# VectorE places the first query group and half of the first key group of a two-layer transformer kernel, and the step list gets other costs

**Trace summary.** One profiled execution on the slowest core, in us unless ns is written; L12 is line 12 of the kernel. 1 busy time (PEld: TensorE's weight loads), 2 busy tenths in 40 slices (PEclk: granted clock), 3 DMA queues, 4 the chain that ended last, 5 costly groups with the idle time before them and its releaser, 6 DMA issues. The chain is left out here.

```text
span 425.2 us, 6863 instructions; the slowest of 8 cores (419.6 to 425.2 us)
## 1 busy us (share of the span) xinstructions
PE 384.2 (90%) x2646; PEld 265.1 (62%) x2646; DVE 244.2 (57%) x470; ACT 190.3 (45%) x345; POOL 58.4 (14%) x48
## 2 busy tenths in 40 slices
PE   0497989999999999999987839999999999999987
PEld 0386878876545545445476725776777786776664
DVE  3949996689868768740267763545536334233431
ACT  1333660356766777666432712653345254231121
POOL 0334405500000000000020623042013000000000
PEclk9998998999999999999998987999999999999999
DMA  7905735103033212008223353505214135012581
GB/s 199 321 19 150 241 79 154 52 2 77 19 62 74 54 27 76 3 3 253 103 72 136 103 183 99 141 18 141 64 49 119 44 99 186 0 39 74 180 262 54
DMA packets 18008, 42.84 MB, mean 101 GB/s; under 512 B 4636, under 2 KB 7468, under 8 KB 17720
## 3 DMA queue, kind: packets, MB, share of 16 engines
q1 hardware_dynamic: 17976, 42.41, 33.3%
HBM read 33.09 MB, written 4.33 MB: 88 GB/s over the span
## 5 line engine op out<-in xcount | busy, mean ns | idle before, releaser
L876 DVE TENSOR_REDUCE b_maxes<-bank 128x2 f32<-128x1024 f32 (+2 forms) x96 | 87.0, 952 | 21.7 <-PE bank L931 13.9
L847 ACT ACTIVATE work<-bank 128x512 f32<-128x512 f32 x125 | 69.0, 596 | 40.1 <-PE bank L931 30.7
L1033 PE MATMUL bank<-work,v_all 128*32 128x512 f32 (+3 forms) x336 | 40.2, 495 | 0.0
L1757 DVE CUSTOM_DVE_ANT_0 work<-bank,work 128x1024 f32<-128x1024 f32 x16 | 19.5, 1220 | 22.0 <-PE bank L1919 14.6
L1813 POOL TENSOR_TENSOR d_wk_lo<-wk_raw,spare 128x1024 fp32r<-128x1024 f32 x4 | 9.6, 2400 | 160.0 <-DVE acc L268 135.6
L1849 PE MATMUL bank<-xT_hi,spare 128*128 128x512 f32 x64 | 27.2, 425 | 2.5 <-DVE xT_lo L1508 2.5
L1623 ACT COPY heads<-bank 128x512 f32<-128x512 f32 x16 | 9.4, 586 | 41.6 <-PE bank L1928 41.6
L1883 PE MATMUL bank<-work,xqT 128*128 128x384 f32 (+1 forms) x80 | 25.9, 466 | 1.5 <-DVE work L1703 1.5
L1009 PE MATMUL bank<-xT_hi,xT_lo 50*128 50x512 f32 (+3 forms) x120 | 25.6, 426 | 0.2 <-ACT work L847 0.2
L1849 PE MATMUL bank<-xT_hi,d_wk_lo 128*128 128x512 f32 x64 | 25.8, 403 | 0.0
L1849 PE MATMUL bank<-xT_lo,spare 128*128 128x512 f32 x64 | 25.7, 401 | 0.0
(11 more groups left out here) (194 smaller groups left out, 798.1 us busy)
## 6 DMA issues: line engine op xcount, KB each, us to landing
work<-in_gu SPq DMA_DIRECT2D x8, 768.0 KB, 4.4
work<-in_down SPq DMA_DIRECT2D x8, 384.0 KB, 3.2
wk_raw<-in_w_k SPq DMA_DIRECT2D x4, 512.0 KB, 4.4
work<-in_w_q SPq DMA_DIRECT2D x4, 512.0 KB, 9.2
work<-in_w_v SPq DMA_DIRECT2D x4, 512.0 KB, 3.6
v_all<-x SPq DMA_DIRECT2D x32, 64.0 KB, 2.2
work<-x SPq DMA_DIRECT2D x32, 64.0 KB, 2.3
work<-in_w_o SPq DMA_DIRECT2D x4, 512.0 KB, 3.5
```

What stands on the lines that cost most here:

```text
L847: nc.scalar.activation(probs(head, n), bank[:, E_BANK + t % 3, :], ACT.Exp, scale=SCALE0).then_inc(exped, 1)
L876: last = nc.vector.tensor_reduce(maxes[:, p % 2, c, :, i], bank[:, first:first + 2, col:col + w], AX_X, ALU.max, negate=True)
L1033: last = nc.tensor.matmul(bank[32 * h:32 * h + 32, values_bank(g, c), first - c * CH:end - c * CH], v_all[:, j, g * GH + h, :], src, start ...
L1757: nc.vector.tensor_tensor_reduce(probs[:, h % NPROBS, :], bank[:, S_BANK:S_BANK + NC, :] .rearrange("p b t -> p (b t)"), mask, -1.0, 3.0e3 ...
```

**Old kernel.**

| what | before |
|---|---|
| median of 3 runs | 426.46 us (426.22 to 426.67) |
| the profiled execution's own time | 427.15 us |
| its span on the slowest core | 425.2 us |
| spans of the 8 cores | 419.6 to 425.2 us |
| TensorE matmul busy | 384.2 us (90%) |
| VectorE busy | 244.2 us (57%) |
| ScalarE busy | 190.3 us (45%) |
| GpSimd busy | 58.4 us (14%) |
| TensorE in the chain that ended last | 42% of the span |
| TensorE busy from 230 to 240 us, from 240 to 260 us | 10.00 us of 10, 10.22 us of 20 |
| mean granted TensorE clock from 220 to 230, 230 to 240, 240 to 260 us | 0.83, 1.00, 0.83 |

**Computes.**

```python
def _L1_attn_ref(x, wq_sem, wk_sem, wq_geo, wk_geo, wv, wo, gate_logit):
    H, DS, DG, DV = (16, 64, 64, 128)
    ...
    qs = (x @ wq_sem).reshape(b, sl, H, DS)
    ksem = (x @ wk_sem).reshape(b, sl, H, DS)
    qg = _rope((x @ wq_geo).reshape(b, sl, H, DG))
    kg = _rope((x @ wk_geo).reshape(b, sl, H, DG))
    v = (x @ wv).reshape(b, sl, H, DV)
    ...
    scores = g * sem_scores + (1.0 - g) * geo_scores
    scores = jnp.where(causal[None, None], scores, NEG_INF)
    attn = jax.nn.softmax(scores, axis=-1)
    out = jnp.einsum('bhqk,bkhd->bqhd', attn, v).reshape(b, sl, H * DV)
    return out @ wo

def _moe_forward(...):
    routing_weights = jax.nn.softmax(router_logits.astype(jnp.float32), axis=-1)
    topk_w, topk_idx = jax.lax.top_k(routing_weights, TOP_K)
    topk_w = topk_w / (jnp.sum(topk_w, axis=-1, keepdims=True) + 1e-20)
    ...
    # 32 experts, each h = silu(gate) * up, acc + w_e * (h @ dn_w.T), and one shared expert

xn = _layernorm(x, axis=-1)
x = x + _L1_attn_ref(xn, ...) + _L1_ffn_ref(xn, ...)
```

**Change tried.** VectorE writes the rotated queries of group 0 straight to their rows (eight sums of 32 rows x 128 in place of two of 128 x 128 and eight transfers), and copies the rotated keys of group 0, second half, from `rot` to their rows (eight copies of 32 x 512 in place of eight transfers). All other `MK` and `MQ` stay transfers. The sums of the queries become a step of their own, `QS`. The route is cut in two: three steps for the shared expert's gate stay first, the other steps come after the scores of head 3. The second split of key weights on GpSimd comes after the rotation of keys (0, 1). `T 0` stands after two of the four joins, and keys (0, 1) before `Q 0`. In the simulation that makes the lists, transfers get longer durations (`MK` 7.0, `MQ` 6.5, weight loads 4.0 to 5.5) and hold their queue longer, and TensorE's steps need their weights loaded; so the lists of all engines can differ to the end of the kernel.

```diff
--- before.py
+++ after.py
@@ -77,6 +77,7 @@
 HIDDEN_WIDTH = [SW] * SHG + [GW] * NEG
 L1_BANKS = 5
 NPROBS = 2
+KEYS_BY_VECTOR, QUERIES_BY_VECTOR = {(0, 1)}, {0}
 RING_NAME = {"Q": "w_q1", "WV": "w_v1", "WO": "w_o1"}
 RING_ORDER = [("w_q1", g) for g in range(G1)] + [(n, g) for g in range(G1) for n in ("w_v1", "w_o1")]
 assert NQ == P and HG * DV == CH and 2 * DS == P and SH % (SHG * P) == 0
@@ -1162,6 +1163,9 @@
     done, free, orders, pending, uses = {}, {}, {}, [], []
     bank_free = {n: 0.0 for n in range(L1_BANKS)}
 
+    def mover(g, c):
+        return "dve" if (g, c) in KEYS_BY_VECTOR else "sp"
+
     def mu(w):
         return 2 * KT * w * 4 / 2400
 
@@ -1175,6 +1179,17 @@
         return cost[s[0]]
 
     def pe_needs(s):
+
+        n = s[0]
+        if n in RING_NAME and (at := RING_ORDER.index((RING_NAME[n], s[1]))) >= Layer1.NRING:
+            loaded = [("sp", ("load_ring", at - Layer1.NRING))]
+        elif n in ("MU", "DN") and s[1] >= 2:
+            loaded = [("sp", ("load_gu" if n == "MU" else "load_down", s[1] - 2))]
+        else:
+            loaded = []
+        return loaded + data_needs(s)
+
+    def data_needs(s):
 
         n = s[0]
         if n in ("KS", "KR"):
@@ -1190,7 +1205,7 @@
         if n == "S":
             h = s[1]
             g = h // HG
-            need = [("sp", ("MQ", g)), ("act", ("Q", g))] + [("sp", ("MK", g, c)) for c in range(NC)]
+            need = [("dve", ("QS", g)) if g in QUERIES_BY_VECTOR else ("sp", ("MQ", g))] + [(mover(g, c), ("MK", g, c)) for c in range(NC)]
             need += [("act", ("KS", g, c)) for c in range(NC)]
             return need + ([("dve", ("S", h - 1))] if h else [])
         if n in ("TA", "TB"):
@@ -1214,17 +1229,21 @@
             k = s[1] * NC + s[2] - 1
             return [("pool", ("KR", k // NC, k % NC))] if k >= 0 else [("dve", ("T", NC - 1))]
         if (e, n) == ("pool", "KR"):
-            return [("sp", ("MK", s[1] - 1, s[2]))] if s[1] else [("sp", ("own", 0))] if s[2] else []
-        if (e, n) == ("pool", "W") and s[1] == 0:
-            return [("dve", ("norm", 0))]
-        if (e, n) == ("dve", "Q") and s[1] >= 2:
+            return [(mover(s[1] - 1, s[2]), ("MK", s[1] - 1, s[2]))] if s[1] else [("sp", ("own", 0))] if s[2] else []
+        if (e, n) == ("pool", "W") and s[1] <= 1:
+            return [("pool", ("KR", 0, 1)) if s[1] else ("dve", ("norm", 0))]
+        if s == ("route", 1):
+            return [("dve", ("S", 3))]
+        if (e, n) == ("dve", "Q") and s[1] >= 1:
+            return [("dve", ("QS", s[1] - 1))]
+        if (e, n) == ("dve", "QS") and s[1] >= 2 and s[1] - 2 not in QUERIES_BY_VECTOR:
             return [("sp", ("MQ", s[1] - 2))]
         if (e, n) == ("sp", "MK") and s[1] >= 2:
             return [("pe", ("S", (s[1] - 1) * HG - 1))]
         if (e, n) == ("act", "MU") and s[1] >= 1:
             return [("dve", ("G", s[1] - 1))]
         if (e, n) == ("dve", "G"):
-            return [("dve", ("route", 0))] + ([("pe", ("HT", s[1] - 2))] if s[1] >= 2 else [])
+            return [("dve", ("route", 0 if s[1] < SHG else 1))] + ([("pe", ("HT", s[1] - 2))] if s[1] >= 2 else [])
         if (e, n) == ("dve", "S") and s[1] >= NPROBS:
             return [("pe", ("TB", s[1] - NPROBS))]
         if (e, n) in (("act", "TA"), ("dve", "TB")) and s[1] >= 2 * HG:
@@ -1256,11 +1275,14 @@
                 out.append(split(s[1] + 2))
             return out
         if n == "KR":
-            return [[("dve", s, 2.4, (0, 1)), ("pool", s, 2.6, ()), ("sp", ("MK",) + s[1:], 2.6, ())]]
+            return [[("dve", s, 2.4, (0, 1)), ("pool", s, 2.6, ()), 
+                     (mover(*s[1:]), ("MK",) + s[1:], 3.5 if s[1:] in KEYS_BY_VECTOR else 7.0, ())]]
         if n == "Q":
-            return [[("act", s, 1.5, ()), ("dve", s, 1.9, (0,)), ("sp", ("MQ", s[1]), 2.4, ())]]
+            if s[1] in QUERIES_BY_VECTOR:
+                return [[("act", s, 1.5, ()), ("dve", s, 1.2, (0,)), ("dve", ("QS", s[1]), 2.8, ())]]
+            return [[("act", s, 1.5, ()), ("dve", s, 1.2, (0,)), ("dve", ("QS", s[1]), 0.7, ()), ("sp", ("MQ", s[1]), 6.5, ())]]
         if n == "R":
-            return [[("dve", s, 0.6, (0,)), ("act", s, 0.5, ()), ("dve", ("route", 0), 4.5, ())]]
+            return [[("dve", s, 0.6, (0,)), ("act", s, 0.5, ()), ("dve", ("route", 0), 0.7, ()), ("dve", ("route", 1), 4.5, ())]]
         if n == "MU":
             return [[("act", s, 0.5, ()), ("dve", ("G", s[1]), 1.5, (0, 1))]]
         if n == "HT":
@@ -1302,7 +1324,7 @@
             e, s, dur, freed = entry[2][0]
             orders.setdefault(e, []).append(s)
             done[e, s] = at + dur
-            free[e] = at + ((0.6 if s[0] in ("MK", "MQ") else 0.1) if e == "sp" else dur)
+            free[e] = at + ((5.2 if s[0] in ("MK", "MQ") else 0.4) if e == "sp" else dur)
             for part in freed:
                 bank_free[entry[3][part]] = at + dur
             start(entry[2][1:], at + dur + LAT, entry[3])
@@ -1318,9 +1340,9 @@
     wishes = [s for h in range(H1) for s in ([("S", h)] + ([("TA", h - 1), ("TB", h - 1)] if h else []))]
     wishes += [("TA", H1 - 1), ("TB", H1 - 1)]
     keys = [[("KR", g, 0), ("KR", g, 1), ("KS", g, 0), ("KS", g, 1)] for g in range(G1)]
-    join = [("join", j) for j in range(TPC, NT)] + [("T", 0)]
+    join = [("join", TPC), ("join", TPC + 1), ("T", 0)] + [("join", j) for j in range(TPC + 2, NT)]
     turns = [("T", 1)]
-    first = join + [keys[0][0], keys[0][2], ("Q", 0), keys[0][1], keys[0][3], ("R", 0)]
+    first = join + [keys[0][0], keys[0][2], keys[0][1], ("Q", 0), keys[0][3], ("R", 0)]
     tails = [(n, g) for g in range(G1) for n in ("PX", "WV", "WO")]
     ups, downs = [("MU", m) for m in range(NM)], [(n, m) for m in range(NM) for n in ("HT", "DN")]
 
@@ -1371,11 +1393,11 @@
         for chain in followers(s):
             start(chain, now + LAT, banks)
         if s[0] in ("Q", "WV", "WO"):
-            start([("sp", ("load_ring", RING_ORDER.index((RING_NAME[s[0]], s[1]))), 0.0, ())], now + LAT, ())
+            start([("sp", ("load_ring", RING_ORDER.index((RING_NAME[s[0]], s[1]))), 4.0, ())], now + LAT, ())
         elif s[0] == "MU":
-            start([("sp", ("load_gu", s[1]), 0.0, ())], now + LAT, ())
+            start([("sp", ("load_gu", s[1]), 5.5, ())], now + LAT, ())
         elif s[0] == "DN":
-            start([("sp", ("load_down", s[1]), 0.0, ())], now + LAT, ())
+            start([("sp", ("load_down", s[1]), 4.0, ())], now + LAT, ())
     settle(1e8)
     assert not pending
     return orders, {use: n for n, use in enumerate(uses)}
@@ -1442,6 +1464,7 @@
     OUT_BANK, S_BANK, RING_BANK = 0, 1, 3
     PLAN, USE = layer1_plan()
     MOVES = 2 * HG * 16
+    Q_SUMS = [2 * sum(1 for n in range(g + 1) if n not in QUERIES_BY_VECTOR) for g in range(G1)]
 
     def place(step, part=0):
         return bank[:, RING_BANK + USE[step, part] % L1_BANKS, :]
@@ -1533,7 +1556,7 @@
                 elif name == "MQ":
 
                     g = step[1]
-                    sp.wait_ge(q_rotated, 2 * (g + 1))
+                    sp.wait_ge(q_rotated, Q_SUMS[g])
                     for half in range(2):
                         for i in range(HG):
                             sp.dma_start(q[geo_rows(i, half), g * HG + i, :],
@@ -1652,11 +1675,13 @@
                 wait_read(dve, step)
                 route(nc.vector.tensor_reduce(neg_top[:], logits[:, 0:NE], AX_X, ALU.max, negate=True))
 
-            def routes():
+            def gate_share():
                 dve.wait_ge(route_exp, 2)
                 route(nc.vector.tensor_scalar(gate_1[:], gate_exp[:], 1.0, None, ALU.add))
                 route(nc.vector.reciprocal(gate[:], gate_1[:]))
                 route(nc.vector.tensor_scalar(half_gate[:], gate[:], 0.5, None, ALU.mult))
+
+            def routes():
                 route(nc.vector.reciprocal(inv[:], total[:]))
                 route(nc.vector.tensor_scalar(soft[:], expd[:], inv[:, 0:1], None, ALU.mult))
                 route(nc.vector.max(top[:], soft[:]))
@@ -1688,7 +1713,7 @@
                 elif name == "R":
                     read_logits(step)
                 elif name == "route":
-                    routes()
+                    gate_share() if step[1] == 0 else routes()
                 elif name == "KR":
                     _, g, c = step
                     n = g * NC + c
@@ -1702,14 +1727,24 @@
                     nc.vector.tensor_tensor(prod[:, 1, :], b, sin[:, cols], ALU.mult).then_inc(key_prod, 1)
                     nc.vector.tensor_tensor(prod[:, 2, :], a, sin[:, cols], ALU.mult).then_inc(read_out(step, 0), 1)
                     nc.vector.tensor_tensor(prod[:, 3, :], b, cos[:, cols], ALU.mult).then_inc(read_out(step, 1), 1)
+                elif name == "MK":
+
+                    _, g, c = step
+                    dve.wait_ge(key_rot, 2 * (g * NC + c + 1))
+                    for half in range(2):
+                        for i in range(HG):
```

(21 more changed lines are left out.)

**Outcome.** Change in run time: -1.0%.

| what | before | after |
|---|---|---|
| times | 425.91 to 426.67 us | 420.07, 422.62 and 423.48 us |
| ratio, 95% interval | | 0.990 (0.9856 to 0.9945) |
| the profiled execution's own time, span of its slowest core | 427.15 us, 425.2 us | 423.48 us, 421.6 us |
| layer 1, median core (all cores) | 203.7 us (202.1 to 204.6) | 198.4 us (198.3 to 199.3) |
| TensorE idle in layer 1, median core | 14.1 us | 9.2 us |

Runs on a chip in its disturbed state, where the cores of a die show a lower clock, are left out of all comparisons. Layer 1 is counted in each core's timeline from the joins that follow the wait for TensorE's sequencer to the end of the last product; TensorE's idle time is that stretch less its busy time in it. Layer 1 is the better ruler here: the cores reach it at 213 to 221 us in either kernel, and the time is that of the slowest core.

A forecast was written before the change was run, and what follows sets the result against it. TensorE's 8.2 us wait for key transfers before the first scores was the bound. Gains of 5.7 us (hole), 1.9 us (clock) and up to 0.8 us (first turn) make 8.4 us; less 1 us, 419.0 us, range 415.5 to 424.0.

The forecast's parts named there:

- The bound: TensorE before the first scores: one 8.2 us wait for key transfers into v_all, nearly gapless work behind it to the end.
- The end of VectorE's chain: VectorE before the first scores: sums 2.3 us, copies at most 5.4 us, ending by 251 us at worst.
- the stall: VectorE's SBUF-to-SBUF work stops while GpSimd works on its split: 2.3 us added; without it the copies end at 248.5 us.
- The filler: TensorE before the first scores: next group's keys and first expert product leave about 2.5 us of hole, 5.7 us gained.
- The clock at the first scores: First scores on TensorE, at half clock before (3.74 us against 1.88 us for the next head): 1.9 us of clock gained.
- The first turn: Moved ahead of two joins, which fill part of TensorE's 2.5 us wait there: up to 0.8 us gained.
- What was given back: Small waits in the new order: 1 us taken off the gain.
- The rival of 429 us: Head 4 listed before its keys: two new 5 us waits with low clock outweigh the hole; slower at chance 0.09.

**Why the time came in range, and which steps of the prediction failed.**

The prediction gave 419 us, a range of 415.5 to 424 us. The measured median is 422.6 us, a ratio of 0.990 (0.9856 to 0.9945). From the 426.46 us before, a gain of 7.4 us was forecast and 3.8 us came; the range was wide enough for that.

**The main cause.** TensorE idles less in layer 1, 9.2 us in place of 14.1 us, nearly all of it in front of the first scores. By the median core its three waits there went from 2.5 + 1.5 + 7.8 = 11.8 us to 1.6 + 4.2 = 5.8 us. A new wait of 0.55 us came behind them. That makes 5.5 us, and layer 1 became 5.3 us shorter, 203.7 to 198.4 us. What takes the idle time away is how much work is listed ahead of the first scores, more than how early they start. With both placements given back to transfers and the route left undivided and early, the scores started at 34.8 us in place of 29.6 us, and layer 1 took 193.3 us in place of 198.4 us: 2.9 us of that is idle time, most of the rest the clock, which stayed at 1.00. With the placement alone they started at 38.2 us, later than the 36.8 us of before, and the kernel still took 0.989 of before (0.984 to 0.9946). The gains don't add: with the new list and the early route, the placement by VectorE costs 4.9 us (198.2 us against 193.3 us), all of it ahead of head 4. By the idle time it is the copies of the keys that cost: with the queries alone placed, on another chip, TensorE was idle for 5.9 us, 3.3 us less than in the change.

**The bound: right.** It named the 8.2 us wait for the key transfers, with nearly gapless work behind it. That hole shrank, and most of what it lost reached the end.

**The end of VectorE's chain: near, its terms off.** It put the copies' end between 248.5 and 251 us (its terms give 248.7 us without the stall). They ended 29.3 us into layer 1, which is 247.9 us on the clock of the profile before, 0.6 us ahead of the range. The copies took 3.56 us, not 5.4: 0.68 us was the duration of a product that reads PSUM, and a copy of 32 x 512 within SBUF took 0.42 us. The sums took 3.35 us, of which the stall by GpSimd's split was 1.15 - 0.28 = 0.87 us, not 2.3: only the first sum was held, for the rest of the split. The Trainium skill (GPSIMD Engine Reference, section Specifications) says that GpSimd shares its SBUF interfaces with VectorE, and that instructions with two SBUF inputs or in a two-port mode contend. The trace agrees with its 1,152 ns beside 283 ns.

**The filler: failed.** The prediction counted on the next group's keys and an expert product, and so on 2.5 us of hole, 5.7 us less than before. The list put a second expert block there and the keys behind the scores. In the slowest core TensorE was through at 245.9 us and waited 4.2 us until 250.1 us; the hole gave 3.6 us by the medians. The 1.5 us wait ahead of the first expert product, which wasn't in the sum, went too, which brings TensorE to the hole earlier. The keys stay behind because of the banks. The two expert blocks fill four of the five PSUM banks of the ring, the keys need two, and VectorE, which frees them, reads the first block only behind its sums and copies (at 250.5 us, with the scores already running). The code that makes the list shows it: on its own clock TensorE stands still from 30.6 to 34.1 us there. With 12 us in place of 3.5 us for the copies it lists the same order, and with six banks in place of five it puts the keys ahead of the scores.

**The clock at the first scores: failed.** It counted 1.9 us back, since the first scores would run at full clock. They took 3.59 us in the slowest core (2.6 to 3.75 us in all, 3.75 us before) against 1.88 us for the next head: a hole of 4.2 us still left TensorE at 1.2 GHz for a part of them or all. The size was right: with the hole filled by products that nobody reads, the first scores took 1.96 us and layer 1 was 1.6 us shorter. The Trainium skill (TensorE: Matmul & The Clock Gate, section What's actually happening) has the clock depend on how busy the engine has just been, and this run agrees.

**The clock behind the first turn: left out, and luck.** In six of the eight cores of before, the 2.5 us wait for the first turn was followed by 3.4 us at a granted clock of 0.50, and their first scores start at 36.3 to 37.9 us in place of 35.4 and 35.8 us in the other two. In the changed kernel the wait is 1.6 us and no core shows it. That gives these cores about 1.5 us by the distance of the products (0.43 us in place of 0.23 us), which the prediction put at nothing. It makes up for much of the clock that didn't come back at the scores. Some of it goes again: the two lots of eight transposes take 1.41 and 1.64 us in place of 1.04 us each.

**The first turn: right in kind.** Up to 0.8 us were given to it. The first keys start 6.50 us into layer 1 against 7.05 us, 0.55 us earlier, and the wait there fell by 0.9 us.

**What was given back.** The prediction held 1 us for it. The first scores start 7.3 us earlier and layer 1 ends 5.3 us earlier, so 2.0 us were given back. Some 0.9 us of these are no loss but order: 2.8 us of keys moved behind the scores, 1.9 us of an expert block ahead of them. 0.55 us is the new wait.

**The rival of 429 us: not seen, but near.** It feared new holes where the list brings heads too early. In the changed kernel the divided route did no harm: with it undivided and early, layer 1 took 198.2 us in place of 198.4 us. With transfers given back and the route left behind head 3, it stood between two masks and opened a hole of 5.6 us, and the kernel took 0.998 of before (0.9949 to 1.0016). The low clock of that chip has a part in this, as TensorE's idle time in layer 1 was 10.1 us even so, against 14.1 us before.

**What stays open.** Whether a sixth bank would shorten the changed kernel was not run. Why one of the three chips grants 0.81 of the clock for 15 us at a time, to the kernel with transfers back as to the one with its hole filled, is not known; queries alone by VectorE and transfers with an early route were never run on the same chip.
